# Early decoding and read-back of the slots of 20 of 25 groups, and a run compared in two blocks

## What was changed

Groups 0 to 19 (`EARLY`) are decoded within the turns, in turn 21, and their planes are written in turn 22. They are turned six source tiles at a time in turns 21 to 23, stored, and four chunks of tile 0 are read back, all before the join. The five last groups are decoded behind the last turn, and turned 25 tiles at a time. The turned rows have two tensors in DRAM. The row buffers of the attention loop are allocated earlier, and three buffers of the preparation now lie in them. The compare of a run has two blocks in place of two full ones: moves by 1 to 18 places for all 36 edges (`near`), and moves by 19 to 36 places for the last 18 edges alone (`far`).

```diff
-HALF_X = 12
+EARLY = (CHUNKS - 1) * CHUNK
+TURN = (6, BTILES // 2)
...
+def load_slot_rows(k, tile, e):
+
+    g0 = (e % CHUNKS) * CHUNK
+    part, g0 = (0, g0) if g0 < EARLY else (1, g0 - EARLY)
+    src = k.rows_d[part][tile, g0:g0 + CHUNK, :, :].rearrange("g i e -> (g i e)")
+    k.sp.dma_start(k.rows[:, e % HOMES, :, :, :].rearrange("p g i e -> p (g i e)"),
+                   src.partition_broadcast(P)).then_inc(k.rows_in[e % HOMES].sem, 16)
...
-        same = [k.buf(ctx, f"sameb{i}", [P, 2 * TWOS_RUN, RUN], BF16) for i in range(2)]
+        half = TWOS_RUN // 2
+        near = [k.buf(ctx, f"near{i}", [P, 2, half, RUN], BF16) for i in range(2)]
+        far = [k.buf(ctx, f"far{i}", [P, 2, half, TWOS_RUN], BF16) for i in range(2)]
...
-        rows16 = k.buf(ctx, "rows16", [P, 2, BTILES, GROUPS], F16)
+        parts = ((0, EARLY), (EARLY, GROUPS))
+        rows16 = [k.buf(ctx, f"rows16_{h}", [P, 2, BTILES, g1 - g0], F16) for h, (g0, g1) in enumerate(parts)]
...
-        x_halves = ((0, HALF_X), (HALF_X, PAIRS))
-        pt = [projection.turned[:].bitcast(F16)] + [projection.out[:, i, :].bitcast(F16) for i in range(2)]
         pc = k.bank(ctx, "pc2")
+        pt = [pc[:].bitcast(F16), projection.turned[:].bitcast(F16)]
+        n_early = 2 * -(-BTILES // TURN[0])
...
-        def moved(t, g):
-
-            row = t[:, g, 0:RUN]
-            return bass.AP(row.tensor, row.offset, [row.ap[0], [2, TWOS_RUN], [1, RUN]])
+        def moved(g, row, first, n):
+
+
+            of = tiles01[:, :, g, 0:RUN]
+            return bass.AP(of.tensor, of.offset + 2 * row + first, [of.ap[0], of.ap[1], [2, half], [1, n]])
...
-            v.wait_ge(k.slots_out.sem, k.slots_out.at(GROUPS))
-            for h, (x0, x1) in enumerate(x_halves):
-                t = slice(2 * x0, 2 * x1)
-                bits = placed[:, t, :].bitcast(U16)
-                v.tensor_scalar(filled[:, t, :], bits, 0.5, None, ALU.is_gt, ALU.add,
-                                accum_out=k.full[:, h:h + 1]).then_inc(k.full_s.sem, 1)
-                v.tensor_scalar(place[:, t, :], bits, P - 1, None, ALU.bitwise_and).then_inc(k.codes.sem, 1)
-                v.tensor_scalar(second[:, t, :], bits, 2.0 ** 15 - 0.5, 256.0, ALU.is_gt, ALU.mult).then_inc(k.codes.sem, 1)
-                v.tensor_scalar(exponent[:, t, :], bits, 7, None, ALU.logical_shift_right).then_inc(k.codes.sem, 1)
-                v.wait_ge(k.full_s.sem, k.full_s.at(h + 1))
-                v.wait_ge(k.codes.sem, k.codes.at(3 * h + 1))
-                v.scalar_tensor_tensor(rows16[:, 0, t, :], place[:, t, :], 1.0, filled[:, t, :], ALU.add,
-                                       ALU.mult).then_inc(k.decoded.sem, 1)
-                v.wait_ge(k.codes.sem, k.codes.at(3 * h + 3))
-                v.scalar_tensor_tensor(rows16[:, 1, t, :], second[:, t, :], -0.5, exponent[:, t, :], ALU.mult,
-                                       ALU.add).then_inc(k.decoded.sem, 1)
-            bits = placed[:].bitcast(U16)
-            v.scalar_tensor_tensor(k.slots[:, 0, :, :], place, 1.0, filled[:], ALU.add, ALU.mult).then_inc(k.planes.sem, 1)
-            v.tensor_scalar(k.slots[:, 2, :, :], second[:], 1.0, None, ALU.max).then_inc(k.planes.sem, 1)
-            v.tensor_scalar(k.slots[:, 1, :, :], bits, 11, HIGH_D - 1, ALU.logical_shift_right,
-                            ALU.bitwise_and).then_inc(k.planes.sem, 1)
-            v.tensor_scalar(k.slots[:, 3, :, :], bits, 7, LOW_D - 1, ALU.logical_shift_right,
-                            ALU.bitwise_and).then_inc(k.planes.sem, 1)
+                if turn == EARLY + 1:
+                    decode(0)
+                if turn == EARLY + 2:
+                    planes(0)
+            decode(1)
+            planes(1)
             v.wait_ge(k.full_ps.sem, k.full_ps.at(1))
             v.tensor_reduce(k.filled[:], pc[0:1, 0:2], AX.X, ALU.add).then_inc(k.filled_s.sem, 1)
+        def decode(h):
+
+            of = slice(*parts[h])
+            v.wait_ge(k.slots_out.sem, k.slots_out.at(parts[h][1]))
+            bits = placed[:, :, of].bitcast(U16)
+            v.tensor_scalar(filled[:, :, of], bits, 0.5, None, ALU.is_gt, ALU.add,
+                            accum_out=k.full[:, h:h + 1]).then_inc(k.full_s.sem, 1)
+            v.tensor_scalar(place[:, :, of], bits, P - 1, None, ALU.bitwise_and).then_inc(k.codes.sem, 1)
+            v.tensor_scalar(second[:, :, of], bits, 2.0 ** 15 - 0.5, 256.0, ALU.is_gt, ALU.mult).then_inc(k.codes.sem, 1)
+            v.tensor_scalar(exponent[:, :, of], bits, 7, None, ALU.logical_shift_right).then_inc(k.codes.sem, 1)
+            v.wait_ge(k.full_s.sem, k.full_s.at(h + 1))
+            v.wait_ge(k.codes.sem, k.codes.at(3 * h + 1))
+            v.scalar_tensor_tensor(rows16[h][:, 0, :, :], place[:, :, of], 1.0, filled[:, :, of], ALU.add,
+                                   ALU.mult).then_inc(k.decoded.sem, 1)
+            v.wait_ge(k.codes.sem, k.codes.at(3 * h + 3))
+            v.scalar_tensor_tensor(rows16[h][:, 1, :, :], second[:, :, of], -0.5, exponent[:, :, of], ALU.mult,
+                                   ALU.add).then_inc(k.decoded.sem, 1)
+
+        def planes(h):
+            of = slice(*parts[h])
+            bits = placed[:, :, of].bitcast(U16)
+            v.wait_ge(k.decoded.sem, k.decoded.at(2 * h + 1))
+            v.tensor_copy(k.slots[:, 0, :, of], rows16[h][:, 0, :, :]).then_inc(k.planes.sem, 1)
+            v.tensor_scalar(k.slots[:, 2, :, of], second[:, :, of], 1.0, None, ALU.max).then_inc(k.planes.sem, 1)
+            v.tensor_scalar(k.slots[:, 1, :, of], bits, 11, HIGH_D - 1, ALU.logical_shift_right,
+                            ALU.bitwise_and).then_inc(k.planes.sem, 1)
+            v.tensor_scalar(k.slots[:, 3, :, of], bits, 7, LOW_D - 1, ALU.logical_shift_right,
+                            ALU.bitwise_and).then_inc(k.planes.sem, 1)
...
-            for odd, t in enumerate((tile0, tile_odd)):
-                v.tensor_tensor(same[i][:, odd * TWOS_RUN:(odd + 1) * TWOS_RUN, :], under(tile1[:, g, :], TWOS_RUN),
-                                moved(t, g), ALU.is_equal).then_inc(k.same.sem, 1)
+            for to, row, first, n in ((near[i], half, 0, RUN), (far[i], 0, TWOS_RUN, TWOS_RUN)):
+                v.tensor_tensor(to[:], tile1[:, g, first:].unsqueeze(1).unsqueeze(1).to_broadcast([P, 2, half, n]),
+                                moved(g, row, first, n), ALU.is_equal).then_inc(k.same.sem, 1)
...
@@ -776,16 +803,35 @@
                     tensor_place(turn - 1)
                 if turn < GROUPS:
                     projection.products(turn)
-            for n, (h, i, x) in enumerate((h, i, x) for h, (x0, x1) in enumerate(x_halves) for i in range(2)
-                                          for x in range(x0, x1)):
-                if n in (0, 2 * HALF_X):
-                    pe.wait_ge(k.decoded.sem, k.decoded.at(2 * h + 2))
-                if n >= 24 and n % 8 == 0:
-                    pe.wait_ge(k.rows_sb.sem, k.rows_sb.at(n // 8 - 2))
-                pe.transpose(pt[n // 8 % 3][0:2 * GROUPS, (n % 8) * P:(n % 8 + 1) * P],
-                             flat(rows16[:, i, 2 * x:2 * x + 2, :]), identh[:]).then_inc(k.rows_t.sem, 1)
+                if turn > EARLY:
+                    turn_early(turn - EARLY - 1)
+            pe.wait_ge(k.decoded.sem, k.decoded.at(4))
+            for n in range(2 * 2):
+                turn_rows(1, n, n)
+            pe.wait_ge(k.rows_sb.sem, k.rows_sb.at(3))
             pe.wait_ge(k.full_s.sem, k.full_s.at(2))
             pe.matmul(pc[0:1, 0:2], k.ones[:, 0:1], k.full[:], start=True, stop=True).then_inc(k.full_ps.sem, 1)
+
+        def turn_rows(h, n, at):
+
+            t0 = n // 2 * TURN[h]
+            rows = flat(rows16[h][:, n % 2, t0:min(t0 + TURN[h], BTILES), :])
+            pe.transpose(pt[h][0:rows.shape[1], at * P:(at + 1) * P], rows, identh[:]).then_inc(k.rows_t.sem, 1)
+
+        def turn_early(i):
+
+            if i == 0:
+                pe.wait_ge(k.decoded.sem, k.decoded.at(2))
+            elif 8 * i < n_early:
+                pe.wait_ge(k.rows_sb.sem, k.rows_sb.at(i))
+            for n in range(8 * i, min(8 * i + 8, n_early)):
+                turn_rows(0, n, n % 8)
+
+        def copy_rows(h, n0, n1, m):
+            first = h * n_early
+            a.wait_ge(k.rows_t.sem, k.rows_t.at(first + n1))
+            a.activation(flat(k.slot_rows[0:m, first + n0:first + n1, :]), pt[h][0:m, 0:(n1 - n0) * P],
+                         ACT.Copy).then_inc(k.rows_sb.sem, 1)
...
         def tensor_rank(g):
-            parts = [same[g % 2][:, j, :].rearrange("p (a t) -> p a t", t=2) for j in range(RUN)]
-            parts += [prod[:, :, j, :] for j in range(EVEN, TILES)] + [prod2[:, :, j, :] for j in range(EVEN // 2)]
+            i = g % 2
             to = pr[:, 0:RUN].rearrange("p (a t) -> p a t", t=2)
+            parts = [(near[i][:, odd, j, :], pr[:, 0:RUN]) for odd in range(2) for j in range(half)]
```

(83 more changed lines are left out.)

## The computation

```python
h = jnp.maximum(_layernorm(x), 0.0)
q = (h[src] @ qW).reshape(e, 4, 24)
k = (h[dst] @ kW).reshape(e, 4, 24)
v = (h[dst] @ vW).reshape(e, 4, 24)
exp_s = jnp.exp(jnp.clip(jnp.einsum('ehd,ehd->eh', q, k), -10.0, 10.0))
norms = segment_sum(exp_s, src, n)[src]
res = segment_sum((exp_s / (norms + 1e-08))[:, :, None] * v, src, n).reshape(n, d)
x = x + h + res
# then three more graph layers over the same edges (softmax aggregation,
# ten propagation steps, two graph convolutions)
```

## Baseline

| | |
|---|---|
| median of 3 runs | 4032.88 us (4032.17 to 4033.18) |
| the profiled execution's own time | 4033.83 us |
| its span in the trace | 4032.1 us |
| TensorE (PE) busy | 3868.6 us, 96% of the span |
| VectorE (DVE) busy | 1835.6 us, 46% |
| ScalarE (ACT) busy | 1303.0 us, 32% |
| GpSimd (POOL) busy | 526.1 us, 13% |
| PE's share of the chain that ended last | 90% |
| DVE's share of that chain | 6% |

### Profiler output for the unedited kernel

The page is one execution under the profiler, slowest core; times in us unless marked ns, Lnnn a source line. Parts: engine busy times, 40 slices in busy tenths (PEclk is TensorE's granted clock), DMA queues, the critical chain, the costliest instruction groups (busy, mean ns, idle before and its releaser), DMA issues.

```text
span 4032.1 us, 123897 instructions
## 1 busy us (share of the span) xinstructions
PE 3868.6 (96%) x46211; PEld 3661.2 (91%) x46211; DVE 1835.6 (46%) x4386; ACT 1303.0 (32%) x3904; POOL 526.1 (13%) x714
## 2 busy tenths in 40 slices
PE   3779999999989999999999999999999998999999
PEld 2669999999965666999999999999999998999998
DVE  8989999999984224222222222222222222331211
ACT  1238878878872101222222222222222121111100
POOL 1005555555530000000000000000000000000000
PEclk9989999999989999999999999999999999999999
DMA  1029999999973332666666666666666565666674
GB/s 40 3 49 234 228 230 231 229 230 232 229 211 110 110 110 85 230 203 203 203 203 203 203 203 203 203 203 202 202 202 202 202 202 178 205 217 209 210 221 140
DMA packets 437966, 747.74 MB, mean 185 GB/s; under 512 B 197295, under 2 KB 330543, under 8 KB 437804
## 3 DMA queue, kind: packets, MB, share of 16 engines
q1 hardware_dynamic: 432808, 744.50, 61.4%
q10 hardware_dynamic: 4996, 0.88, 0.1%
HBM read 621.82 MB, written 83.32 MB: 175 GB/s over the span
## 4 chain that ended last, share of the span: by engine, by line
PE 90%; DVE 6%; ACT 1%; issue 1%; DMA 1%; SPq 0%; ACTq 0%; DVEq 0%
PE sum L1731 48%; PE sum L1379 18%; PE pk L1118 10%; PE pr L1141 7%; PE pq L1130 3%; PE pc L1154 2%; DVE onerank L759 2%; PE l L465 1%; DVE bt L731 1%; DVE prodb L748 1%; DVE vals L741 0%; PE l L449 0%; DMA X<-in_x_dram 0%; PE sum L1558 0%; DVE sameb L736 0%
## 5 line engine op out<-in xcount | busy, mean ns | idle before, releaser
L1731 PE MATMUL sum<-u2b,ring 128*128 128x192 f16 x12005 | 993.9, 246 | 0.0
L1731 PEld LDWEIGHTS sum<-u2b,ring 128*128 128x128 fp8e4 x12005 | 992.9, 98 | 0.3
L1731 PE MATMUL sum<-y,ring 128*128 128x192 f16 x11662 | 962.9, 246 | 0.0
L1731 PEld LDWEIGHTS sum<-y,ring 128*128 128x128 fp8e4 x11662 | 962.2, 98 | 0.0
L1740 DVE TENSOR_TENSOR z<-lo,sum 128x96 f32<-128x96 f32 x441 | 112.0, 254 | 990.6 <-ACT lo L1755 990.3
L1118 PE MATMUL pk<-kv,hT 128*128 128x192 f16 x4900 | 486.2, 247 | 12.5 <-DVE hT L1011 9.7
L1118 PEld LDWEIGHTS pk<-kv,hT 128*128 128x128 f16 x4900 | 405.5, 99 | 19.5 <-DVE hT L1011 10.0
L1379 PE MATMUL sum<-u,ring 128*128 128x385 f16 x2401 | 404.4, 329 | 11.0 <-ACT u L1521 11.0
L1379 PEld LDWEIGHTS sum<-u,ring 128*128 128x128 fp8e4 x2401 | 236.0, 98 | 172.7 <-issue 11.9
L1141 PE MATMUL pr<-wv,hs_wide 128*128 128x101 f32 x2450 | 322.4, 279 | 1.6 <-POOL wv L1074 1.6
L1755 ACT ACTIVATE lo<-sum 128x96 f32<-128x96 f32 x441 | 110.2, 250 | 656.7 <-PE sum L1731 656.1
(11 more groups left out here) (242 smaller groups left out, 3475.9 us busy)
## 6 DMA issues: line engine op xcount, KB each, us to landing
ring<-adjacency_t SPq DMA_DIRECT2D x490, 800.0 KB, 4.3
ring<-adjacency SPq DMA_DIRECT2D x147, 896.0 KB, 4.8
rows<-slot_rows_d SPq DMA_DIRECT2D x249, 320.0 KB, 4.2
adjacency<-row SPq DMA_DIRECT2D x49, 800.0 KB, 4.5
adjacency_t<-col SPq DMA_DIRECT2D x49, 800.0 KB, 4.8
col<-row SPq DMA_TRANSPOSE x245, 4.4
out_dram<-X SPq DMA_DIRECT2D x6, 336.0 KB
ed<-in_dst_dram ACTq DMA_DIRECT2D x25, 18.0 KB, 1.7
```

The costliest lines, as they stand in the source:

```text
L1731: m = pe.matmul(ps[r][:, 0:2 * D], w[:, t // 2, :, t % 2], n["this"][:, t, 0:2 * D], start=t == 0, stop=t == TILES - 1)
```

## On the chip

Change in run time: -0.25%.

The changed kernel takes 4022.4 us (4020.91 to 4024.55, 13 runs) against 4032.77 us of the kernel before beside it (4031.36 to 4033.91, 13 runs): a ratio of 0.9975, 95% interval 0.9968 to 0.9983, or 10.4 us less. In a second series it took 4020.26 us against 4031.93, 11.7 us less (ratio 0.9972, 0.9960 to 0.9983).

The account below looks back on a forecast made before the run. VectorE was taken to bound the turns, before a serial 18 us tail. Compare saving 4 us, decoding adding about 5.5 and a shorter tail put the first one-hot at 269, not 280.27: about 11 us off, 4021.5 us, range 4018.5 to 4027.

Parts of the forecast that it names:

- VectorE bounds the turns: In the turns, VectorE's full-size operations run back to back with no idle time before them.
- Compare, predicted to save 4 us: In the turns, the second compare shrinks from 648 to 324 elements, saving some 0.17 us a turn over 25 turns.
- The price of half a nanosecond per element: In the turns' compare, each element costs about half a nanosecond; used to price the smaller operation's saving.
- Decoding within the turns, predicted to cost 5.5 us: Decoding and planes of 20 groups on VectorE: 6.4 us, about 5.5 with overlap; turns end some 1.5 us later.
- The doubt: In the moved decoding, passes on rows of 20 with stride 25 may lose their fast mode, losing some 4 us.
- The tail, predicted to bring the first one-hot to 269 us: Behind the last turn: decoding 2 us, transposes and copy about 1, table load 1.3, join 0.4; one-hot 0.3 later.
- Everything behind only starts earlier: Behind the attention's start, everything only starts earlier, so about 11 us come off the whole.
- The feared stall inside the turns: Turning and copying inside turns 21 to 23 stalls the pipeline, late chunk arrives late: 4042 us; slower 0.04.

## Looking back

### Why the prediction was right

**The main cause.** The attention loop starts 11.3 us earlier, at 270.01 in place of 281.31 us, and everything behind it keeps its length, so the end comes 11.5 us earlier in the trace (10.4 and 11.7 in the medians of two series). The stretch between the last placement and that start shrank by 12.9 us (19.38 to 6.49), while the turns grew by 1.6. Of the 12.9 us, 10.5 went because decoding, turning, storing and reading back of 20 of 25 groups no longer stand there in a row: with that work put behind the last turn again the stretch took 17.0. Another 2.3 went by the tail's new form (22 transposes in place of 50, fewer copies and stores, chunks stored in two parts). Taking the change apart on the chip gives its shares at the start of the attention: the form of the tail 2.55 us (the kernel with only that: 278.76), the smaller compare 4.29 (with it added: 274.47), and the place within the turns 4.46 (with that as well: 270.01). The three steps lead from the one kernel to the other, so they make up 11.30 us. In the other order the place gives 4.95 and the compare 3.80 (with the place and the full compare the start was at 273.81), so the shares hold to about half a microsecond.

**VectorE bounds the turns: right.** Between 64 and 262 us it is busy for 193.5 of 198 us before and 194.2 after. So a pass that gets smaller there shortens the turns, and one that is put there lengthens them.

**Compare, predicted to save 4 us: right.** A pass of 0.49 us became one of 0.32, and turns shrank from 7.75 to 7.58 us, which is 4.2 us over 25 turns. With the pass at full size again the first product came 3.8 us later; with late decoding in both kernels the difference was 4.3. The price of half a nanosecond per element does not follow from the one row that it was put down to, 648 elements in 488 ns, which is 0.75; as the cost of one more element it holds, since 324 elements fewer took 168 ns less (0.52).

**Decoding within the turns, predicted to cost 5.5 us: right.** The two turns that hold it took 11.96 us (219.55 to 231.51) and 8.97 (231.51 to 240.48) in place of 7.58, together 5.8 us more. Less the 4.2 us of the compare, that leaves the 1.6 us by which the last placement is later. The doubt was whether one-source passes over rows of 20 elements, 25 apart, keep their fast mode (0.25 ns for each further element in the contiguous rows of the kernel before, against 1.05 in a two-operand pass). They do: 1000 elements took 420 to 443 ns, where those contiguous rows, 325 ns for 650 elements and 477 for 1250, put them at an estimated 414 by a straight line; the two-operand pass took 1185. The Trainium skill, "VectorE: DVE Perf Modes", section "What auto-detection actually checks", asks for 16-bit data with step 1 and, for one source, SBUF at both ends and an even outer size; the passes meet that (50 rows), and the trace agrees with it for the rows of 20. The passes over the last five groups, in rows of 5, took 284 to 300 ns for 250 elements where the same line gives 224; why, no run shows.

**The tail, predicted to bring the first one-hot to 269 us: right, 268.97.** Its terms held nearly: decoding of the last five groups 1.5 us (263.95 to 265.49; 2 predicted), transposes and copy 1.4 (to 266.87; 1 predicted), the table load and the activation behind it 1.5 (to 268.38; 1.3 predicted), join and set-up of the loop 0.6 (0.7 predicted). That the sum hits to 0.03 us is in part luck: 0.5 us too much for the decoding made up for what the copies and the load took beyond their prices. The rows of the early groups were there, as predicted: their reads were issued from 252.43 us on, 16.5 us before the first one-hot. The last step that the join waits for is now the table load with its activation, and it begins as soon as the last copy ends; no run moved it. The Trainium skill, "ScalarE: Activation LUTs", section "What ACT_TABLE_LOAD costs", gives 1283 ns for it, as measured here, and about 1380 ns of drain on top; in this tail the activation behind the load starts 0.02 us after it (268.18), so no such drain lies on the path.

**Everything behind only starts earlier: right.** From the first product to the end it takes 3750.8 us before and 3750.6 after. The feared stall inside the turns did not come: after the decoding TensorE's transposes took 0.66 us, while VectorE went on with its next pass, and the turn after the planes has its old pitch (240.48 to 248.06, 7.58 us).

**What the prediction did not see** is that the gain has three parts, one of which needs no overlap at all: the form of the tail alone, with everything behind the last turn and the compare at full size, brought the start from 281.31 to 278.76 us, as the first read was issued 1.66 us earlier and its rows were used 0.89 us sooner after that. Two estimates made for the runs behind it were too large as well: the reads alone, put behind the join, moved the start by 2.9 us and not 4.3, and the whole of the early groups' work, put behind the last turn, by 4.5 us and not 7.

### What to carry to other kernels

A serial tail of decode, turn, store and load behind a pipelined loop can be cut by doing the part that is complete already inside the loop, even on the engine that bounds the loop: 5.8 us of work placed there let everything behind the loop go 4.5 us earlier, because it pulled three other engines' work and a round trip through DRAM with it. Set the price on the bounding engine against the whole chain that it releases, and read the result at the first instruction behind the join. And when an effect is only 2 to 10 us of 4000, compare each variant with the base of its own series, and check it by the time of one event in the trace.

### What the runs showed beside that

- The read of a chunk to all partitions went from issue to use in 3.35 us (268.50 to 271.85) with the early read-back taken out, when the issue of two stores on the same queue had ended 1.0 us before. With the 20 groups decoded behind the last turn it took 3.33 and 3.37 us. In the kernel before it took 4.26, right behind six stores of the same queue (4.13 to its landing).
- TensorE did the first 16 products of the attention in 2.74 us in every kernel, whether it had been idle for 3.7 us or for 9.7. During them the granted clock was 0.50, the lower of its two levels (1.2 GHz), both in the changed kernel (270.00 to 272.75 us) and in the kernel before (281.30 to 284.05), so the shorter pause bought no clock. In the changed kernel it was 0.50 already from 264 to 270 us, with TensorE busy for 0.81 of the 6 us.
- Medians of the same kernel against the kernel before differed between two series by 1.3 us (10.4 and 11.7, from 13 and 7 runs), more than the traces' first product did (270.01 and 270.27).
